# Two rows at a time in a triangular solver, and its small products four heads to a matmul

## What was changed

A pair of rows (2m, 2m+1) is computed by one product and one sum per half. For that `join_pairs` first adds to each odd row of Pn the even row times the one probability that links the two, and sets the diagonal: GpSimd writes 0 on even rows and 1 on odd ones, and VectorE writes 1 on the even ones afterwards. The odd row then depends only on rows before the pair and on the right sides of the pair.

The small products take four heads each: 32 matmuls instead of 128, with the kept rows of four heads as the 32 columns of weights and the probabilities of those heads as 128 moving columns. Only the blocks of a head with itself are wanted; two blockwise transposes bring the 128 x 1024 result into `crossed`, and a third takes the wanted parts out. The kept rows of the first three sub-blocks go to a compact tensor `own`, and GpSimd copies them to Apos in the last sub-block.

```
+        prod = sb("prod", [P, HD, 2, SUB])
+        crossed = sb("crossed", [P, SUB // 4, 4 * (SUB + HD)])
+        own = sb("own", [P, 4, SUB, HD])
...
-    ops = 4 * (SUB - 1)
+    ops = 4 * (SUB // 2)
...
             def later_sums(c):
                 pe.wait_ge(act_kept, c)
                 pe.wait_ge(dve_kept, c)
-                for t in range(SUB):
+                for u in range(SUB // 4):
                     for g in range(4):
-                        row = (I * BH + 4 * t + g) * (HD + 1)
-                        last = nc.tensor.matmul(wide[SUB * g:SUB * (g + 1), t * HD:(t + 1) * HD],
-                                                Ed[0:c * SUB, SUB * g + t, c * SUB:(c + 1) * SUB], Apos[0:c * SUB, row:row + HD],
+                        heads = slice(SUB * g + 4 * u, SUB * g + 4 * u + 4)
+                        last = nc.tensor.matmul(wide[SUB * g:SUB * (g + 1), u * P:(u + 1) * P],
+                                                own[0:c * SUB, g, 4 * u:4 * u + 4, :].rearrange("p t d -> p (t d)"),
+                                                Ed[0:c * SUB, heads, c * SUB:(c + 1) * SUB],
                                                 start=True, stop=True, skip_group_check=True)
-                last.then_inc(later_mm, 1)
+                    if u % 4 == 3:
+                        last.then_inc(later_mm, 1)
...
-                nc.gpsimd.memset(diag, 1.0).then_inc(own_done, 1)
+                nc.gpsimd.memset(diag[:, 0::2], 0.0)
+                nc.gpsimd.memset(diag[:, 1::2], 1.0).then_inc(own_done, 1)
+                if c == NSUB - 1:
+                    pool.wait_ge(act_kept, c)
+                    pool.wait_ge(dve_kept, c)
+                    nc.gpsimd.tensor_copy(rows[0:c * SUB, 0:HD, :, :].rearrange("p d g t -> p g t d"), own[0:c * SUB, :, :, :]).then_inc(own_kept, 1)
...
             def add_later(c):
-                dve.wait_ge(later_mm, c)
-                base(nc.vector.transpose(later[:, :, :], wide[:, 0:SUB * HD].rearrange("p (t d) -> p d t", d=HD)))
+                for i in range(2):
+                    dve.wait_ge(later_mm, 2 * (c - 1) + i + 1)
+                    last = nc.vector.transpose(crossed[:, 4 * i:4 * i + 4, 0:P], wide[:, i * half:(i + 1) * half].rearrange("p (u x) -> p u x", u=4))
+                base(last)
+                base(nc.vector.transpose(later[:, :, :], crossed[:, :, :].rearrange("p u (h x) -> p u h x", h=4)[:, :, :, 0:HD].rearrange("p u h d -> p d u h")))
                 add_term(c, later[:, :, :])
+
+            def join_pairs(c):
+                dve.wait_ge(own_done, 2 * c + 2)
+                q = c * SUB
+                parts = []
+                for m0, keys in ((0, SUB // 2), (SUB // 4, SUB)):
+                    even = slice(q + 2 * m0, q + 2 * m0 + SUB // 2, 2)
+                    odd = slice(q + 2 * m0 + 1, q + 2 * m0 + SUB // 2, 2)
+                    link = Pn.rearrange("p q k -> p (q k)")[:, (q + 2 * m0 + 1) * SUB + 2 * m0:(q + 2 * m0 + SUB // 2) * SUB:2 * SUB + 2]
+                    part = prod[:, m0 // 2:m0 // 2 + 4, :, :].rearrange("p d j k -> p (d j) k")[:, :, 0:keys]
+                    parts.append((part, odd, keys))
+                    nc.vector.tensor_tensor(part, Pn[:, even, 0:keys],
+                                            link.rearrange("p (m a) -> p m a", a=1).broadcast_to([P, SUB // 4, keys]),
+                                            ALU.mult).then_inc(base_done, 1)
+                for i, (part, odd, keys) in enumerate(parts):
+                    dve.wait_ge(base_done, base.n + i + 1)
+                    nc.vector.tensor_tensor(Pn[:, odd, 0:keys], Pn[:, odd, 0:keys], part, ALU.add).then_inc(base_done, 1)
+                base.n += 4
+                first = c * SUB * SUB
+                base(nc.vector.memset(Pn.rearrange("p q k -> p (q k)")[:, first:first + (SUB - 2) * (SUB + 1) + 1:2 * (SUB + 1)], 1.0))
...
                 add_before(c)
+                join_pairs(c)
                 if c:
                     add_later(c)
-                dve.wait_ge(own_done, 2 * c + 2)
                 k0 = t0 + c * SUB
-                for r in range(1, SUB):
-                    n = ops * c + 4 * (r - 1)
+                for m in range(SUB // 2):
+                    n = ops * c + 4 * m
+                    keys = 2 * m + 2
                     for i in range(2):
-                        if r > 1:
+                        if m:
                             dve.wait_ge(row_done, n - 1 + i)
                         ds = slice(i * HD // 2, (i + 1) * HD // 2)
-                        nc.vector.tensor_tensor(prod[:, ds, 0:r + 1], A[:, ds, k0:k0 + r + 1],
-                                                Pn[:, c * SUB + r:c * SUB + r + 1, 0:r + 1].broadcast_to([P, HD // 2, r + 1]),
+                        nc.vector.tensor_tensor(prod[:, ds, :, 0:keys],
+                                                A[:, ds, k0:k0 + keys].rearrange("p d (a k) -> p d a k", a=1).broadcast_to([P, HD // 2, 2, keys]),
+                                                Pn[:, c * SUB + 2 * m:c * SUB + 2 * m + 2, 0:keys].rearrange("p (a j) k -> p a j k", a=1).broadcast_to([P, HD // 2, 2, keys]),
                                                 ALU.mult).then_inc(row_done, 1)
...
-                        nc.vector.tensor_reduce(A[:, ds, k0 + r], prod[:, ds, 0:r + 1], AX_X, ALU.add).then_inc(row_done, 1)
+                        nc.vector.tensor_reduce(A[:, ds, k0 + keys - 2:k0 + keys], prod[:, ds, :, 0:keys], AX_X, ALU.add).then_inc(row_done, 1)
```

More of the change, by code:

```diff
@@ L946, in solve_attention @@
         before = sb("before", [P, SUB, SUB])
-        prod = sb("prod", [P, HD, SUB])
+        prod = sb("prod", [P, HD, 2, SUB])
         later, term = sb("later", [P, HD, SUB]), sb("later_term", [P, HD, SUB])
+        crossed = sb("crossed", [P, SUB // 4, 4 * (SUB + HD)])
+        own = sb("own", [P, 4, SUB, HD])
         mx = sb("mx", [P, 2, BH])
@@ L986, in next_loads @@
                         load_queries(sp, I + 1, b, Qmax[b], Qexp[b], q_stack, max_dram, pre_queries[b])
-                solve_block(nc, I, next_loads if I + 1 < LT else None, Ed, RT, before, rZ, Pn, prod, later, term, A, Apos, ident, bank, big[3], steps)
+                solve_block(nc, I, next_loads if I + 1 < LT else None, Ed, RT, before, rZ, Pn, prod, later, term, crossed, own, A, Apos, ident, bank, big[3], steps)
 def query_loads(I):
@@ L1207, in turn_probs, with solve_block @@
     return last
-def solve_block(nc, I, next_loads, Ed, RT, before, rZ, Pn, prod, later, term, A, Apos, ident, bank, wide, steps):
+def solve_block(nc, I, next_loads, Ed, RT, before, rZ, Pn, prod, later, term, crossed, own, A, Apos, ident, bank, wide, steps):
     k0 = I * steps.N // LT
@@ L1225, in solve_block, with kept_rows @@
         rows = Apos[:, I * BH * (HD + 1):(I + 1) * BH * (HD + 1)].rearrange("p (t g d) -> p d g t", g=4, d=HD + 1)
+        own_kept = sem("own_kept")
+        def kept_rows(c, d0, d1):
+            ks = slice(c * SUB, (c + 1) * SUB)
+            return rows[ks, d0:d1, :, :] if c == NSUB - 1 else own[ks, :, :, d0:d1].rearrange("p g t d -> p d g t")
         @block.sync
@@ L1289, in _ @@
                 act.wait_ge(rows_turned, 2 * c + 1)
-                nc.scalar.copy(rows[ks, 0:4, :, :], wide[ks, 0:half].rearrange("p (d g t) -> p d g t", d=4, g=4)).then_inc(act_kept, 1)
+                nc.scalar.copy(kept_rows(c, 0, 4), wide[ks, 0:half].rearrange("p (d g t) -> p d g t", d=4, g=4)).then_inc(act_kept, 1)
         @block.gpsimd
@@ L1340, in keep_rows @@
                 dve.wait_ge(rows_turned, 2 * c + 2)
-                nc.vector.tensor_copy(rows[ks, 4:8, :, :], wide[ks, half:2 * half].rearrange("p (d g t) -> p d g t", d=4, g=4)).then_inc(dve_kept, 1)
+                nc.vector.tensor_copy(kept_rows(c, 4, 8), wide[ks, half:2 * half].rearrange("p (d g t) -> p d g t", d=4, g=4)).then_inc(dve_kept, 1)
             def add_later(c):
-                dve.wait_ge(later_mm, c)
-                base(nc.vector.transpose(later[:, :, :], wide[:, 0:SUB * HD].rearrange("p (t d) -> p d t", d=HD)))
```

## The program it belongs to

```
probs = jax.nn.softmax(logits + causal_mask, axis=-1)
L = jnp.eye(s) - jnp.tril(probs, -1)
rhs = jnp.diagonal(probs, axis1=-2, axis2=-1)[..., None] * v
A = jax.scipy.linalg.solve_triangular(L, rhs, lower=True)   # 8 x 16 heads, s = 512, head size 8
```

## Where the time went without the edit

| | |
|---|---|
| median of 3 runs | 1374.09 us (1368.44 to 1375.2) |
| span of the profiled execution | 1369.4 us |
| VectorE busy | 901.0 us, 66% |
| TensorE busy, matmuls | 979.6 us, 72% |
| products of the row loop (L1364), 992 | 183.1 us |
| sums of the row loop (L1370), 992 | 177.7 us |

### Profiler output for the unedited kernel

The page is one execution under the profiler, slowest core; times in us unless marked ns, Lnnn a source line. Parts: engine busy times, 40 slices in busy tenths (PEclk is TensorE's granted clock), DMA queues, the critical chain, the costliest instruction groups (busy, mean ns, idle before and its releaser), DMA issues. The chain is left out here.

```text
span 1369.4 us, 29557 instructions
## 1 busy us (share of the span) xinstructions
PE 979.6 (72%) x10741; PEld 772.7 (56%) x10762; DVE 901.0 (66%) x3559; ACT 464.5 (34%) x1066; POOL 334.7 (24%) x390
## 2 busy tenths in 40 slices
PE   5376499990647134986779976879986788987754
PEld 5165399990512022665656565756665676766653
DVE  5656282224779344889878889778878882049867
ACT  2233244444224100431225521225541127951215
POOL 1277155550027363011220011210002131012221
PEclk9989699995559667986679976679996689987767
DMA  9398588855116874520314410313411203421018
GB/s 222 43 202 230 129 239 245 228 145 159 32 39 182 262 190 118 144 59 11 80 36 118 106 52 10 102 44 106 126 55 36 79 26 115 137 61 42 25 31 232
DMA packets 241824, 153.95 MB, mean 112 GB/s; under 512 B 80432, under 2 KB 226096, under 8 KB 241424
## 3 DMA queue, kind: packets, MB, share of 16 engines
q1 hardware_dynamic: 232528, 133.04, 37.8%
q0 software_dynamic: 9152, 19.02, 4.2%
HBM read 96.76 MB, written 55.24 MB: 111 GB/s over the span
## 5 line engine op out<-in xcount | busy, mean ns | idle before, releaser
L1184 DVE TENSOR_REDUCE mx<-banks 128x1 f32<-128x384 f32 (+3 forms) x352 | 202.9, 635 | 56.6 <-PE banks L1108 50.8
L1364 DVE TENSOR_TENSOR prod<-A,Kst_Pn 128x8 f32<-128x8 f32 (+30 forms) x992 | 183.1, 228 | 0.6
L1370 DVE TENSOR_REDUCE A<-prod 128x4 f32<-128x8 f32 (+30 forms) x992 | 177.7, 223 | 0.0
L1164 ACT ACTIVATE Eoff<-banks 128x256 f32<-128x256 f32 (+2 forms) x192 | 114.9, 598 | 86.7 <-PE banks L1093 77.6
L800 POOL DMA_INDIRECT o_dram<-step_o,step_to x80 | 80.2, 1003 | 250.2 <-ACT step_o L789 238.0
L1166 ACT ACTIVATE Ed<-banks 128x256 f32<-128x256 f32 x256 | 98.0, 383 | 111.1 <-PE banks L1093 111.1
L1104 PE MATMUL banks<-masks,identb 128*128 128x128 bf16 (+2 forms) x352 | 89.0, 253 | 60.9 <-DMA Qmax<-q_stack 51.0
L1091 PE MATMUL banks<-Qexp,Kst_Pn 128*128 128x256 bf16 x640 | 115.4, 282 | 21.4 <-DMA Qmax<-q_stack 15.2
L1299 POOL TENSOR_TENSOR A<-A,Kst_Pn 128x256 f32<-128x256 f32 x16 | 14.5, 905 | 439.1 <-DVE Kst_Pn L1329 439.1
L1108 PE MATMUL banks<-Kst_Pn,Qmax 128*128 128x128 bf16 (+3 forms) x491 | 115.6, 305 | 0.0
L756 PE MATMUL banks<-step_xT,step_w 128*128 128x256 f32 x320 | 104.5, 484 | 2.1 <-issue 1.5
(11 more groups left out here) (197 smaller groups left out, 1817.0 us busy)
## 6 DMA issues: line engine op xcount, KB each, us to landing
Kst_Pn<-k_stack SPq DMA_DIRECT2D x32, 512.0 KB, 4.1
rows_dram<-blank SPq DMA_DIRECT2D x12, 858.0 KB, 12.1
e_w<-in_L_w1T_dram SPq DMA_DIRECT2D x39, 256.0 KB, 3.2
e_w<-in_L_w2T_dram SPq DMA_DIRECT2D x39, 256.0 KB, 3.4
Qmax<-q_stack SPq DMA_DIRECT2D x64, 96.0 KB
Qexp<-q_stack SPq DMA_DIRECT2D x64, 96.0 KB
Kst_Pn<-k_stack SPq DMA_DIRECT2D x16, 384.0 KB, 4.1
step_xt<-rows_dram SPq DMA_DIRECT2D x40, 132.0 KB, 2.4
```

The lines of the kernel that those rows point to most:

```text
L1164: nc.scalar.activation(Eoff[:, n % 4, 0:I, :, :].rearrange("p j h q -> p (j h q)"), big[n % n_big][:, 0:I * 2 * P], ACT.Exp, scale=scale)
L1184: nc.vector.tensor_reduce(out, logits, AX_X, ALU.max, negate=True).then_inc(max_done, 1)
L1364: nc.vector.tensor_tensor(prod[:, ds, 0:r + 1], A[:, ds, k0:k0 + r + 1], Pn[:, c * SUB + r:c * SUB + r + 1, 0:r + 1].broadcast_to([P, HD / ...
L1370: nc.vector.tensor_reduce(A[:, ds, k0 + r], prod[:, ds, 0:r + 1], AX_X, ALU.add).then_inc(row_done, 1)
```

## Timing with the edit

The edit saved 3.8% of the run time.

The kernel takes 1320.65 us, the median of 4 runs (1316.65 to 1324.12), against 1372.45 us before: a ratio of 0.962, with a 95% interval of 0.9594 to 0.9647. The profiled execution after spans 1319.9 us, 49.5 less than the one before.

What follows compares the result with a forecast made beforehand. VectorE was taken to pace the solve stages: a block gains 4 x 4.5, less 1.6 and 3 x 1.6, 11.6 us; four give 46, less 6. Predicted 1335 us, 1318 to 1353 in 8 of 10 cases.

Steps and rivals of the forecast that it cites:

- VectorE sets the pace: In a solve stage VectorE is the pacing engine; a sub-block costs 27.5 us, of which 17.7 are the row loop.
- The loop from the costs of the old rows: Row loop on VectorE: sixteen pairs at about 0.82 us each, 13.2 in all, 4.5 us less per loop.
- the case for a slower kernel: Four-level views and strided joins at half rate: pair 1.2 us, added work 3 per sub-block, about 1430 us; slower 0.05.
- The joining: Added to VectorE ahead of each row loop: two products, two sums and a memset, about 1.6 us.
- The small products between loops: Between two loops VectorE gains joining and transposes and loses the wait for small products: net +1.6 us.
- the lost wait: Between loops, VectorE's wait of 2.08 us for the small products goes, as joining fills it and TensorE has fewer matmuls.
- GpSimd's copy: GpSimd copies the kept rows beside VectorE; its cost shares the 6 us taken off with the third sub-blocks.
- TensorE as the next limit in the third sub-block: In the third sub-blocks TensorE arrives last; 6 us are taken off the gain for this and GpSimd's copy.
- TensorE's idle time for the solver's rows: TensorE stood idle waiting for VectorE's rows 4.44 us at one turn and 99.0 us over all sixteen sub-blocks.

## Looking back

### Why the prediction was right, and where its sum was not

The main cause is the one that was named: in the solve stages VectorE sets the pace, and a row loop that computes pairs takes 13.5 us where it took 17.7. Over sixteen loops that is 68.0 us (283.4 to 215.4). With the pairs alone, the small products as before, the kernel took 1337.45 us against 1370.46: 33 us. The full change lies 49.8 us below those 1370.46; the other 16.8 come with the new small products, which alone brought 10.2 (1360.29). The time lay inside the range, near its fast end: 1335 was predicted and 1320.65 measured. That it came so near is in part luck. By the profiled spans the forecast was 16 us too pessimistic between the loops, but some 4 us too optimistic for the loops, and it left out 6.9 us that are lost outside the solve stages.

- **The loop from the costs of the old rows: right.** It was worked out as fixed part plus elements, 13.2 us a loop and 4.5 less; measured 13.5 and 4.25. In the last stage's first loop the pair of 128 elements steps 0.79 us (1192.40 to 1193.19), the pair of 256 steps 1.32 (1200.61 to 1201.93), four instructions each: 0.20 and 0.33 us per instruction. The Trainium skill, VectorE: DVE Perf Modes, section "The TRN2 errata — SBUF-src ops pay a fixed extra latency per instruction", gives 58 cycles plus one per element at 0.96 GHz for an operation from SBUF to SBUF; an estimate from that is 0.194 and 0.327 us for these sizes, and the trace agrees. At 16 elements the same estimate is 0.077 us, and the trace shows a step of 0.104. The four-level views, on which the case for a slower kernel rested, cost nothing that shows: at 96 and 112 elements an instruction steps 0.164 and 0.181 us in the last loop, in the old rows and in the pairs alike. That case had pairs of 1.2 us, 1.5 us more a loop, and 3 us of added work per sub-block; taken sixteen times this comes to about 1446 us, not to the 1430 it named.
- **The joining: about right.** 1.6 us was forecast ahead of each loop; it takes 1.23, and only the four first loops feel it in full (33.3 to 38.3 us ahead of them). Behind a loop it runs while the small products run: with the pairs alone VectorE's wait for these fell from 38.2 to 24.1 us.
- **The small products between loops: the step that failed, by its size.** The forecast set the lost wait at 2.08 us, read from one sub-block of the last stage, and made the stretches between loops 1.6 us longer each, 19 us in all, with 6 more for the third sub-blocks and GpSimd's copy. (Its own terms, 1.6 and 1.9 less 2.08, give 1.4.) Over the twelve sub-blocks the wait was 38.2 us, 3.2 each and up to 4.1. In the full change it is gone: the two transposes from PSUM are preceded by 0.6 us of idle time over all twelve. The stretches grew by 9.2 us (127.3 to 136.5), not 25: the four third ones by 7.8, and the eight others by 1.4 together. What GpSimd's copy costs no run tells apart. The old products took 3.8 to 3.9 us of matmuls a group, with gaps inside them or behind them in which TensorE waited for nothing recorded. The timeline of TensorE before, first group of the last stage, then over the span what the matmuls of that line waited for and who waited for them:

```profile
1246.33 3.55 PE L1258 MATMUL banks<-Apos,Ed 32*32 32x8 f32 x251 [1.24 <-DVE Apos L1341]
1251.08 0.28 PE L1258 MATMUL banks<-Apos,Ed 32*32 32x8 f32 x5 [1.20 <-issue]
```

```profile
  issue: 19.8, 13
...
  DVE later L1345: 38.2, 12
```

So thirteen gaps made 19.8 us, and a group took 4.9 to 7.1 us; the new ones take 3.64 with no such gap.

- **TensorE as the next limit in the third sub-block: right.** With three expert tiles and the turning of the next probabilities to do, TensorE comes to its third turn 2.7 to 5.9 us after VectorE's loop has ended. With 4.0 to 5.1 us of TensorE's work left out of each third sub-block, the kernel took 1312.57 us, and the stretch behind the third loop fell from about 12.0 to 9.3 us in three of the four stages. With the pairs alone, where the products are slow as well, TensorE came 5.1 to 5.7 us late and that stretch took 15.1 to 15.7. There the two parts help each other: the four third stretches grew by 18.1 us with the pairs alone and shrank by 3.7 with the new products alone, but grew by only 7.8 with both. The eight other stretches give that back (2.8 us more, 8.6 less, and 1.4 more with both), since there the joining fills the same wait that the shorter products remove. So between the loops the parts about add up, and of the 4.0 us (by the spans) that they bring together beyond their sum, 3.3 lie outside the solve stages. The forecast also took TensorE's idle time for the solver's rows to be 99.0 us; it was 48.6, since the view counts it before the weight loads and again before the matmuls. And TensorE came without a wait in the third sub-blocks of all four blocks, not of the last alone. The forecast's sum uses neither.
- **What the forecast left out: the way out of a stage.** The solve stages lost 56.4 us (455.5 to 399.1) and the span only 49.5. The other 6.9 lie outside, and the ways out, 7.4 us longer in all, account for them. Before, the next stage's first matmul began 0.94 us after VectorE's last copy in three stages (2.25 to 3.26 us after the change), and behind the last solve stage GpSimd's first copy began 1.29 us after it (3.69). The timeline of GpSimd and then TensorE after, at the end of the first solve stage:

```profile
695.65 0.97 POOL L800 DMA_INDIRECT o_dram<-step_o,step_to  x1 [0.30 <-issue]
```

```profile
699.65 0.58 PE L1093 MATMUL banks<-Qexp,Kst_Pn 128*128 128x256 bf16 x2 [3.35 <-PEq L83]
```

The last scatter of expert rows ends at 696.62, VectorE's last copy at 697.40, the next matmul starts at 699.65: 3.03 us after the scatter. The other two such ends show 3.06 and 3.03 us, and the nine of the other three kernels with pairs 3.02 to 3.04. Before, VectorE's last copy came 3.3 us and more behind the last scatter, and the wait went unseen. So the solver's gain in the fourth sub-block ends where the expert steps end. With the pairs alone these steps start later: behind the longer old products ScalarE comes to the first of them 9.3 to 9.5 us after it began to keep the third sub-block's rows, and 7.3 to 7.8 in the full change. There the ways out cost more, and 11.4 us of gain were lost outside the solve stages. This is read from the traces and no run isolates it.

What stays open is the cause of the gaps inside the old products, though the traces point to the loading of instructions. The gaps stand 1.1 to 2.9 us long at changing places among the 256 records of a group. The profile's page counts 86 packets of 16 KB on an instruction queue before and 68 after: 18 fewer, for 4608 fewer records of TensorE (2304 matmuls and as many weight loads). By the packets' times in the traces, each of the thirteen gaps before ends 1.2 to 1.6 us after such a packet has ended, and each of the thirteen with the pairs alone 1.3 to 1.7 us after one. The Trainium skill, Runtime: NRT & Kernel Launch, section "Instruction fetch mechanics", says that engines fetch instructions in blocks of 16 KiB, mostly hidden; the size agrees with 1.41 MB in 86 packets, and the gaps would be what is not hidden. With each of the 32 products issued as four of 32 columns the queue again counts 86 packets, and they fall into the groups of products as before, but before the matmuls such gaps sum to 0.2 us, not 19.8. If it is the loading of instructions, then a run of records at 14 ns outpaces it and one at 31 ns does not; that was not tried apart.

### What to carry to other kernels

The serial chain of small operations here was paid largely by the instruction: a step took 0.10 us at 8 elements and 0.20 at 128. Doing two rows in one, at the price of a small product ahead of them, pays as long as the fixed part is a large share, and the rows of the old chain, cut into fixed part and slope, forecast the new one well. A wait that a change removes must be summed over all its places, not read from one sub-block: here one row said 2.08 us and the sum over twelve said 3.2 each. A view that lists an engine's weight loads beside its matmuls counts one idle time twice: TensorE's wait for the rows stood there as 99.0 us and was 48.6. And when the pacing engine gets faster, look at each stretch and each stage's way out for the engine that is next in line: 6.9 us of this gain were lost outside the stages that the change made shorter.

### What the runs showed of the hardware

- Matmuls with 32-row outputs in four column groups, f32, at a granted clock of 0.50 (1.2 GHz): 14 ns a record with 8 columns, 31 with 32, 57 with 128. The granted clock stood at 0.50 in all twelve groups of products before and after alike, so the clock is not what changed between them. Each matmul leaves two records.
- A blockwise transpose of 128 x 512 from PSUM took 0.70 us, one of 128 x 1024 from a strided SBUF view 1.94: per element 1.4 times as much. Whether the stride or the memory makes the difference was not tried.
- The next stage's first matmul began 3.02 to 3.06 us after GpSimd's last scatter at the twelve stage ends, in four kernels, where that scatter ended between 1.5 us before and 1.0 us after VectorE's last copy. At the six, in two kernels, where it ended 3.3 to 5.7 us before that copy, the matmul began 0.94 us after the copy.
